# Three float32r products for layer 2's last adjacency product, relu in PSUM, later masks, fewer idle matmuls and a split last store

**Trace summary.** The page is one execution under the profiler, slowest core; times in us unless marked ns, Lnnn a source line. Parts: engine busy times, 40 slices in busy tenths (PEclk is TensorE's granted clock), DMA queues, the critical chain, the costliest instruction groups (busy, mean ns, idle before and its releaser), DMA issues.

```text
span 294.3 us, 7240 instructions; the slowest of 8 cores (291.4 to 294.3 us)
## 1 busy us (share of the span) xinstructions
PE 287.2 (98%) x2432; PEld 266.4 (91%) x2432; DVE 247.7 (84%) x952; ACT 195.5 (66%) x630; POOL 73.6 (25%) x114
## 2 busy tenths in 40 slices
PE   8999989999999999999999999999999999999995
PEld 4788988999999999989999999999999999989895
DVE  2899979999999999899789977798788949449993
ACT  2575676976778888853769568666794786228661
POOL 2200144116153201360214500325103402210101
PEclk9999999999999999999999999999999999999999
DMA  6998331001200000020000000100000001000002
GB/s 164 231 300 166 23 88 51 6 0 38 71 4 18 3 0 4 0 74 0 3 30 27 2 1 2 53 2 1 35 4 2 1 3 38 12 24 2 3 0 72
DMA packets 14894, 11.48 MB, mean 39 GB/s; under 512 B 2949, under 2 KB 13962, under 8 KB 14858
## 3 DMA queue, kind: packets, MB, share of 16 engines
q1 hardware_dynamic: 14858, 11.03, 14.8%
HBM read 8.93 MB, written 2.10 MB: 37 GB/s over the span
## 4 chain that ended last, share of the span: by engine, by line
PE 77%; DVE 3%; ACT 1%; issue 1%; DVEq 0%; ACTq 0%
PE ps L1561 70%; PE ps L1868 5%; PE ps L1575 2%; ACT area_a L668 1%; DVE ps L1144 1%; PE ps L1722 0%; DVE row_max L1144 0%; PE ps L1703 0%; ACT y_hi L613 0%; DVE area_b L1161 0%; PE ps L1681 0%; DVE stats L947 0%; DVE z_lo L1045 0%; DVE zt_lo L1101 0%; ACT exp_adj L594 0%
## 5 line engine op out<-in xcount | busy, mean ns | idle before, releaser
L365 POOL TENSOR_TENSOR rstd<-veps,expo 128x2 f32<-128x2 f32 x32 | 24.5, 767 | 103.6 <-DVE veps L955 103.5
L668 ACT ACTIVATE area_a<-ps,row_max 128x128 f32<-128x128 f32 x128 | 45.7, 398 | 6.5 <-DVE row_max L1144 6.4
L1144 DVE CUSTOM_DVE_ANT_0 ps<-penalty,ps 128x128 f32<-128x128 f32 x128 | 32.7, 324 | 3.3 <-PE ps L1561 3.2
L668 ACT ACTIVATION_READ_ACCUMULATOR area_a<-ps,row_max 128x1 f32 x128 | 30.5, 238 | 0.0
L947 DVE BATCH_NORM_STATS2 stats<-x 128x6 f32<-128x256 f32 x64 | 23.8, 414 | 5.1 <-DMA x<-x 5.1
L407 POOL TENSOR_TENSOR x_biased<-x,bias_rows 128x256 f32<-128x256 f32 x16 | 11.4, 732 | 64.4 <-DVE x L1175 39.1
L1561 PE MATMUL ps<-k_lo,h_hi 128*128 128x256 f32 (+1 forms) x96 | 26.5, 287 | 0.6 <-DVE k_lo L994 0.6
L1561 PE MATMUL ps<-k_hi,h_hi 128*128 128x256 f32 (+1 forms) x96 | 25.8, 279 | 0.0
L1561 PE MATMUL ps<-k_hi,h_lo 128*128 128x256 f32 (+1 forms) x96 | 24.8, 304 | 0.0
L1161 DVE TENSOR_TENSOR area_b<-ps,bias_T 128x512 f32<-128x512 f32 x32 | 21.2, 683 | 1.6 <-PE ps L1868 1.5
L1154 DVE TENSOR_TENSOR area_a<-area_a,inv_exps 128x512 f32<-128x512 f32 x32 | 21.2, 683 | 0.2
(11 more groups left out here) (168 smaller groups left out, 938.1 us busy)
## 6 DMA issues: line engine op xcount, KB each, us to landing
x<-x SPq DMA_DIRECT2D x8, 256.0 KB, 3.9
out_x<-x SPq DMA_DIRECT2D x8, 256.0 KB, 2.4
area_a<-l_wqkv SPq DMA_DIRECT2D x3, 512.0 KB, 10.4
adj_ij<-adj SPq DMA_DIRECT2D x8, 128.0 KB, 5.4
adj_ji<-adj_t SPq DMA_DIRECT2D x8, 128.0 KB, 3.6
area_b<-l_wk SPq DMA_DIRECT2D x3, 256.0 KB, 6.3
area_c<-l_wout SPq DMA_DIRECT2D x1, 512.0 KB, 12.3
area_c<-l_w SPq DMA_DIRECT2D x2, 256.0 KB, 9.5
```

Source lines behind the costliest of these rows:

```text
L365: gp.tensor_tensor(rstd[k][n % 2][:, :], veps[k][n % 2][:, :], expo[:, :], ALU.pow).then_inc(sem[f"rstd{k}"], 1)
L668: e = act.activation(half(exps, q)[:, i, :], bank(f"dots{q}", n)[:, i * N:(i + 1) * N], ACT.Exp, bias=half(row_max, q)[:, i:i + 1], scale= ...
L1144: last = dve.tensor_tensor_reduce(out=scores, in0=penalty[n % 2][:, q // 2, :], in1=scores, scale=1.0, scalar=CAP, op0=ALU.add, op1=ALU.mi ...
```

**Starting point.**

| what | value |
|---|---|
| median of 3 runs | 294.61 us |
| the profiled execution, its own time | 296.12 us |
| its span on the slowest core | 294.3 us |
| spans of the 8 cores | 291.4 to 294.3 us |
| granted TensorE clock | 0.999 to 1.000 |
| PE busy (matmuls) | 287.2 us, 98%, x2432 |
| DVE busy | 247.7 us, 84% |
| ACT busy | 195.5 us, 66% |
| POOL busy | 73.6 us, 25% |
| L1161 DVE 128x512 addition from PSUM, mean | 683 ns |
| L619 ACT whole relu of layer 2, 128x256, mean, 60 to 250 us | 498 ns |
| L498 ACT copy of sup_b, 128x256, median | 384 ns |
| DMA issue of masks, 256 KB, to landing | 8.7 us |
| chain that ended last, PE share | 77% |

**Task.**

```python
x = x + L0(relu(layernorm(x)), adj)       # two-hop propagation
x = x + L1(relu(layernorm(x)), adj)       # graph attention
x = x + L2(relu(layernorm(x)), adj)       # graph convolutions
x = x + L3(relu(layernorm(x)), nodemask)  # 8-head attention

def _gcn_layer(x, adj, W, b):
    support = jnp.einsum('bnf,fh->bnh', x, W)
    return jnp.einsum('bnm,bmh->bnh', adj, support) + b
x = jax.nn.relu(_gcn_layer(batch_graph, adj, W1, b1))
x = jax.nn.relu(_gcn_layer(x, adj, W2, b2))
out = _gcn_layer(x, adj, W3, b3)
```

**Modification.** Layer 2's last product (`s_third`) becomes three float32r products of high and low parts. ScalarE rounds the adjacency and the support to high parts, VectorE makes the low parts. The whole relu is written back into PSUM. The masks load behind `load_x(5)` and `load_adj(5)`, other loads change their order. The idle matmuls inside the stream go from ten to four (the 12 of the warm-up stay). The last store is made per graph. The order of calls on every engine and the table of banks are new.

```diff
-        y_raw = {k: sb(f"y{k}", [P, C, G * N]) for k in (1, 2)}
-        sup_b = sb("sup_b", [P, G, D])
+        sup_b_hi = sb("sup_b_hi", [P, G, D], f32r)
+        sup_b_lo = sb("sup_b_lo", [P, G, D], f32r)
+        adj_hi = sb("adj_hi", [P, G, N], f32r)
+        adj_lo = sb("adj_lo", [P, G, N], f32r)
...
             def relu(layer, n):
-                again(act, f"y{layer}_lo", n, 1)
                 for c in range(C):
-                    act.activation(y_raw[layer][:, c, :], bank(f"Y{layer}", n)[:, c * G * N:(c + 1) * G * N], ACT.Relu,
+                    act.wait_ge(sem[f"y{layer}_hi"], n * C - (C - 1 - c))
+                    y = bank(f"Y{layer}", n)[:, c * G * N:(c + 1) * G * N]
+                    act.activation(y, y, ACT.Relu,
                                    bias=(gb1 if layer == 1 else gb2)[:, c:c + 1]).then_inc(sem[f"y{layer}"], 1)
...
+            def f_adj_hi(n):
+                again(act, "OUT", n, 1)
+                act.wait_ge(*adjs_in(n))
+                copy(adj_hi[:, :, :], adjs(n)[:, :, :]).then_inc(sem["adj_hi"], 1)
...
+            def f_adj_lo(n):
+                again(dve, "OUT", n, 1)
+                dve.wait_ge(*upto("adj_hi", n))
+                dve.tensor_tensor(adj_lo[:, :, :], adjs(n)[:, :, :], adj_hi[:, :, :].bitcast(fp32), ALU.subtract).then_inc(sem["adj_lo"], 1)
+
+            def s_sup_b_lo(n):
+                again(dve, "OUT", n, 1)
+                dve.wait_ge(*upto("sup_b", n))
+                dve.tensor_tensor(sup_b_lo[:, :, :], bank("SUP_B", n)[:, 0:G * D].rearrange("p (g d) -> p g d", g=G),
+                                  sup_b_hi[:, :, :].bitcast(fp32), ALU.subtract).then_inc(sem["sup_b_lo"], 1)
...
             def s_third(n, /, **after):
                 free(after)
+                o = [bank("OUT", n)[:, g * D:(g + 1) * D] for g in range(G)]
+                pe.wait_ge(*upto("adj_lo", n))
                 for g in range(G):
                     pe.wait_ge(sem["sup_b"], n * G - (G - 1 - g))
-                    last = mm(bank("OUT", n)[:, g * D:(g + 1) * D], adjs(n)[:, g, :], sup_b[:, g, :])
+                    mm(o[g], adj_lo[:, g, :], sup_b_hi[:, g, :], start=(g == 0), stop=False)
+                    mm(o[g], adj_hi[:, g, :], sup_b_hi[:, g, :], start=False, stop=False)
+                pe.wait_ge(*upto("sup_b_lo", n))
+                for g in range(G):
+                    last = mm(o[g], adj_hi[:, g, :], sup_b_lo[:, g, :], start=False, stop=True)
                 last.then_inc(sem["OUT"], 1)
...
+            def store_last(g):
+                sp.wait_ge(*upto(f"x4_{g}", PAIRS))
+                sp.dma_start(out[(PAIRS - 1) * G + g], x4[:, g, :]).then_inc(sem["out_done"], 16)
...
             load_x(1)
             load_columns()
             load_wv_t()
             load_w1_t()
+            load_x(2)
             load_weight("k2")
-            load_x(2)
+            load_bias_rows()
+            load_weight("k0")
+            load_weight("k1")
             load_x(3)
-            load_bias_rows()
-            load_weight("k1")
-            load_weight("k0")
-            load_weight("w1")
             load_adj(1)
...
-            load_masks()
             load_adj_t(3)
             load_x(5)
-            load_adj(4)
             load_adj(5)
+            load_masks()
...
-            "warm": (0, 1, 2, 3, 4, 1, 1, 0, 4, 4, 5),
+            "warm": (0, 0, 1, 1, 1),
```

More of the change, by code:

```diff
@@ L337, in _ @@
             load_x(7)
+            load_adj_t(4)
+            load_adj_t(5)
+            load_adj(7)
             load_x(8)
-            load_adj_t(4)
-            load_adj(7)
-            load_adj_t(5)
+            load_adj(8)
+            store(1)
             load_adj_t(6)
-            store(1)
-            load_adj(8)
             store(2)
             load_adj_t(7)
+            load_adj_t(8)
             store(3)
-            load_adj_t(8)
             store(4)
@@ L352, in _ @@
             store(7)
-            store(8)
-            sp.wait_ge(sem["out_done"], 16 * PAIRS)
+            store_last(0)
+            store_last(1)
+            sp.wait_ge(sem["out_done"], 16 * (PAIRS + 1))
         @block.gpsimd
@@ L426, in _ @@
             power(0, 4)
+            distance(1)
             power(1, 2)
-            masks(1)
             power(0, 5)
             power(2, 1)
-            distance(1)
+            power(1, 3)
             x2_bias(1)
-            bias(1)
-            power(1, 3)
             power(0, 6)
             power(2, 2)
-            distance(2)
-            x2_bias(2)
             power(3, 1)
             power(1, 4)
+            x2_bias(2)
+            power(2, 3)
+            masks(1)
+            bias(1)
+            x3_bias(1)
+            distance(2)
+            x2_bias(3)
             masks(2)
-            power(2, 3)
-            x2_bias(3)
-            x3_bias(1)
             power(0, 7)
+            masks(3)
             power(3, 2)
-            masks(3)
             power(1, 5)
+            power(2, 4)
             bias(2)
[L450 to L453, removed]
+            x2_bias(4)
             power(1, 6)
             x3_bias(2)
-            x2_bias(4)
+            power(3, 3)
+            power(2, 5)
+            distance(3)
+            x2_bias(5)
+            masks(4)
             power(0, 8)
-            power(3, 3)
+            bias(3)
+            x3_bias(3)
+            power(3, 4)
+            distance(4)
             power(1, 7)
-            power(2, 5)
-            distance(4)
-            x3_bias(3)
             bias(4)
             masks(5)
-            power(3, 4)
             distance(5)
-            x2_bias(5)
             power(2, 6)
-            x2_bias(6)
             x3_bias(4)
             power(3, 5)
+            power(1, 8)
+            x2_bias(6)
+            power(2, 7)
+            masks(6)
             bias(5)
-            power(1, 8)
-            distance(6)
             x2_bias(7)
-            masks(6)
-            bias(6)
-            power(2, 7)
             x3_bias(5)
@@ L481, in _ @@
             power(2, 8)
+            distance(6)
+            masks(7)
+            bias(6)
             distance(7)
+            bias(7)
+            x3_bias(6)
             x2_bias(8)
[L484 to L487, removed]
             power(3, 7)
@@ L490, in _ @@
             power(3, 8)
+            masks(8)
             distance(8)
@@ L718, in _ @@
             f_exp0(4)
+            f_logits1(2)
             f_apply2(1)
-            high_part("wk", INNER)
+            f_exp1(2)
+            f_trans_T(4)
             f_zt(1)
[L722 to L725, removed]
+            f_sup2(5)
+            f_row_logit(5)
             relu_hi(1, 1)
-            f_sup2(5)
-            f_exp_adj(2)
+            relu(1, 1)
+            f_z1(2)
             f_agg1(4)
-            relu(1, 1)
-            f_row_logit(5)
-            f_z1(2)
             f_exp0(5)
@@ L757, in _ @@
             f_apply1(4)
-            f_trans_T(6)
             s_q(1)
+            s_sup_a(2)
             s_k_01(1)
-            s_sup_a(2)
+            relu_hi(2, 2)
             f_logits1(4)
-            relu_hi(2, 2)
+            relu(2, 2)
+            f_apply2(3)
+            f_agg1(6)
+            f_zt(3)
+            f_adj_hi(2)
             f_exp1(4)
-            relu(2, 2)
-            f_agg1(6)
-            f_apply2(3)
             s_sup_b(2)
+            f_exp_adj(2)
+            s_exps(3, 1)
@@ L785, in _ @@
             s_q(2)
-            s_k_01(2)
+            f_logits1(5)
             relu_hi(2, 3)
-            f_logits1(5)
             f_sup2(7)
             relu(2, 3)
+            f_apply2(4)
             f_exp1(5)
+            s_ot(1, 1)
+            s_ot(0, 1)
+            f_row_logit(7)
+            s_exps(2, 2)
             f_zt(4)
+            s_sup_b(3)
+            relu_hi(1, 4)
+            s_exps(0, 2)
             s_exps(1, 2)
+            relu(1, 4)
+            f_z1(5)
+            s_exps(3, 2)
@@ L794, in _ @@
             f_exp_adj(3)
[L795 to L803, removed]
             f_exp0(7)
-            relu(1, 4)
+            s_sup_a(4)
+            s_h3(3)
+            f_neg(5)
+            f_trans_T(7)
             f_apply1(6)
[L807 to L810, removed]
+            f_adj_hi(4)
@@ L811, in _ @@
+            f_elu(5)
+            s_v(2)
             relu_hi(2, 4)
+            relu(2, 4)
             f_agg1(7)
[L813 to L817, removed]
             s_q(3)
-            f_h0(8)
-            s_sup_b(4)
             s_k_01(3)
             f_apply2(5)
+            f_logits1(6)
+            s_ot(1, 2)
             s_ot(0, 2)
             f_exp1(6)
-            s_ot(1, 2)
+            s_sup_b(4)
+            s_exps(0, 3)
@@ L826, in _ @@
             f_zt(5)
-            s_exps(0, 3)
+            s_exps(3, 3)
+            f_z1(6)
             s_exps(1, 3)
+            f_h0(8)
             s_exps(2, 3)
-            s_exps(3, 3)
+            f_exp_adj(4)
             relu_hi(1, 5)
-            f_z1(6)
```

(339 more changed lines are left out.)

693 lines of the change are left out of this document (294 added, 399 removed), and 38 rows, old and new, of the table BANK.

**Forecast.** TensorE was taken to bound most of the kernel, loads and short chains the start. Product 1.1, idle matmuls 0.5, store 0.3, start 1.5, less 0.5 for VectorE: about 2.9 us less, 291.7 us, range 288.5 to 295.3.

**Outcome.** The kernel needs nearly the same time, 0.33% less.

| | before | after |
|---|---|---|
| median time, first comparison | 294.83 us (10 runs) | 293.92 us (10 runs) |
| ratio, first comparison | | 0.9967, 95% interval 0.9955 to 0.9979 |
| median time, second comparison, on chip 2 | 294.66 us (29 runs) | 294.16 us (12 runs) |
| ratio, second comparison | | 0.9990, 0.9969 to 1.0011 |
| span of the profiled execution, slowest core | 294.3 us | 292.0 us |

The new kernel is 0.9 us faster in the first comparison. In the second the medians are 0.5 us apart, and the interval includes no change. 2.9 us were forecast, and 293.92 us lies inside the range that was given.

A forecast was written before the change was run, and what follows sets the result against it.

The forecast's parts named there:

- The start: First 10 to 20 us: loads and short chains hold it; later masks, earlier second x and new call order give 1 to 2 us.
- The later masks: At the start: loading the masks later helps free the full DMA queue, part of the 1 to 2 us estimate.
- The idle matmuls: First 34 us: six fewer at 0.23 us, at most 1.4 us; counted as 0.5 us because TensorE often waits there.
- The last store: End of the kernel: half of the 2.6 us store can leave earlier, worth about 0.3 us.
- The product: Layer 2's last product on TensorE: 0.14 us saved per pair, about 1.1 us over eight pairs.
- TensorE's price per matmul: In the last product: a float32r matmul takes 0.12 us, six take 0.72 us, against 0.86 us for two float32 ones.
- VectorE's charge: Low parts of adjacency (0.35 us) and support (0.68 us) per pair, about 8 us; 0.5 us charged as TensorE waits.
- The rival of 297 us: Full VectorE stretches follow its 1 us per pair in most pairs, adding 5 us or so; chance of slower 0.18.

The follow-up runs named there:

- four versions with the later masks: The new kernel with its last product in float32 (293.76 us), without the product's low parts (293.81 us), last store whole (294.25 us), or without seven weights' low parts (293.57 us).

**Why the prediction was right or wrong.**

The direction was right; the gain was 0.9 us where 2.9 us were forecast. The range held the time only by its width. In means over executions, the mean span of the eight cores fell by 0.87 us, the slowest core's distance above it by 0.23 us, and 0.40 us came back behind the spans.

**The main cause of the measured outcome.** The whole gain comes from what is not the product. With the product alone put back to float32 the kernel took 293.76 us against 294.54 us of before (ratio 0.9972, 0.9963 to 0.9981), as fast as with the product changed (0.9967). That gain of 0.9 us has two parts. The mean span falls by 0.5 us (291.77 to 291.29), and 0.43 us is what the split last store is worth, as the new kernel with its store whole showed (291.35 against 290.92, standard error 0.14). And the slowest core stands only 0.52 us above the mean where it stood 0.99 us above it. Two things that spread the cores go with the old order. One is a lowered clock on single cores: 32 of 488 core readings of before have a mean granted clock under 0.9975, none of 80 of this kernel. It explains a part: the 37 of 61 executions of before without such a reading still took 294.33 us, with the slowest core 0.81 us above the mean. The other is a wait of VectorE for the fifth x, 0.3 to 1.7 us on 12 of 24 profiled cores with the old order and on none of 48 with the new one. How the rest divides between the two was not isolated.

**The start: the largest term, forecast at 1.5 us, was nearly nothing, and this is the step that failed.** The reasoning was that the DMA engines are 97% busy from 10 to 20 us and TensorE takes few records there, so loads bind, and a new order with later masks frees them. What is left of the 0.5 us of mean span after the store is 0.05 us, with a standard error of about 0.15, for order, loads, masks and idle matmuls together. A busy queue was taken for a binding one. In the new kernel and its versions with the float32 product and with the whole store the chain of waits goes back through a load on 7 of 32 profiled cores; on the other 25 it has no load in it and runs through TensorE, ScalarE and VectorE. VectorE does not explain the start alone either: with 6.9 us of its work left out the mean span fell by 0.56 us. For the old kernel the chain cannot be followed ahead of 47 us. The reading that the term rested on was also of one core: its slowest took 63 records in that stretch, its eight cores 66.4 in the mean, and the new kernel's 67.9. (The forecast wrote 9.2 and 6.3 records per 10 us for what are 92 and 63; the comparison does not change.)

**The later masks are the part of this term that was right, at a quarter of its size.** In the old order the issue of SyncE behind the masks takes 3.4 to 8.1 us, the fifth x lands late on half of the cores, and VectorE waits for it by 0.36 us in the mean. Put there in the new kernel, they cost about 6 us of time (300.62 us over six runs, ratio 1.0192), because that issue holds up the fifth x itself. Since the start as a whole gave 0.05 us, the rest of the new order seems to have cost what the masks gave back; that is a difference of means within about two standard errors, and no run isolates it.

**The idle matmuls, forecast at 0.5 us, are worth nothing.** Without six of them the kernel before has a ratio of 1.0009 (0.9995 to 1.0023). They filled time in which TensorE waited. The price of 0.23 us each was right and did not matter.

**The last store, forecast at 0.3 us, gave 0.43 us.** The mechanism was right.

**The product, forecast at 1.1 us less 0.5 us for VectorE, gave 0.39 us of mean span and nothing in the time.** TensorE's price per matmul was right: the starts are 0.12 us apart, so six matmuls take 0.71 us in place of 0.86. But in place, against the same kernel with the float32 product, the eight products save 0.90 us and not 1.2 us: the last pair saves 0.07 us and the first costs 0.07 us more. VectorE's charge was near: with the low parts left out the mean span falls by 0.29 us (290.90 to 290.61), and the new work was 8.8 us, 0.42 us for the adjacency's low part where 0.35 was taken. The two together are 0.68 us, so about 0.2 us of what TensorE no longer does becomes waiting somewhere; where was not traced. The rival of 297 us, a full VectorE that pushes every pair, did not occur.

**The term that was missing: the end of the run outside the span.** In 61 executions of the kernel before, the time was the slowest span plus 1.79 to 1.91 us, 1.84 us in the mean. In the new kernel the mean distance is 2.24 us in the first comparison and 2.64 us in the second, 0.4 to 0.8 us more. In profiled executions with the three products one to six cores fetch one more 16 KB block of instructions after their last instruction, landing 2.7 to 3.1 us behind it; of 32 profiled cores with the float32 product none does. Where the span of such a core is within about a microsecond of the slowest, its fetch ends the run: one run took 293.77 us with a slowest span of 291.0 us and a fetch that landed at 294.0 us. This took back what the product had given. It is shown by its presence in every kernel with the three products and its absence in all others, and by the times; that the longer instruction lists are what brings it about is an inference. It comes also without VectorE's new operations, so VectorE's list is not the one.

In "Runtime: NRT & Kernel Launch", section "Instruction fetch mechanics", the Trainium skill says that a sequencer fetches its instructions in 16 KiB blocks through a DMA queue of its own, and that the cost of crossing a block is mostly hidden. The block size agrees with this trace's 16,384 bytes on q8; at the end of this kernel it is not hidden.

**What to carry to other kernels.**

Price a change in the stretch where it acts, but ask of each freed microsecond who picks it up: of 1.2 us that were priced for TensorE's work 0.90 us was saved in place and 0.39 us reached the spans. A queue that is 97% busy is not yet the queue that binds: look for the load in the chain of waits, and on several cores. Here the load that did matter was one transfer behind a slow neighbour. The idle-time fillers cost nothing to keep or to drop. When spans improve and the time does not, look behind the last instruction of each core, and judge by many executions' spans and not by two profiles.

**What the runs showed of the hardware.**

- A run of this kernel ends 1.84 us after its slowest span, with 1.79 and 1.91 us as its bounds in 61 runs, unless a core still fetches a block of instructions: in the profiled runs that landed up to 3.1 us after that core's end.
- Right behind the two loads of masks (256 KB of bytes, and nodemask turned, single bytes, 2 KB) the next issue of SyncE took 3.4 to 8.1 us on 32 profiled cores instead of about 0.4 us. Where another issue came about 10 us later it took 0.4 us. Which of the two loads does it was not separated.
- Small dips of the granted clock on single cores are common in the kernel before (32 of 488 readings, about one core in fifteen, mean clock near 0.993; such cores have a span of 293.1 us in the mean, the others 291.7 us). They were not seen in 80 readings each of the new kernel's first comparison and of its version with the float32 product; over the new kernel's two comparisons and its four versions with the later masks 10 of 520 readings are under 0.9975. In the one of before that was profiled the dip lies in the first 20 us. With the masks put ahead again, 28 of 40 readings are under it; in its profile the clock fell behind TensorE's wait of 4.9 us.
